# Sinkhorn rounds: another order of the four groups on VectorE and TensorE, all scaling by VectorE, two rounds in a loop pass

## The diff under test

Five things: GpSimd no longer spreads group 0 (VectorE does); in TensorE's order `turn(3)` stands ahead of `to_rows(1)` instead of behind it; in VectorE's order the three steps of a group (transpose, reciprocal, spread) are calls of their own and those of neighbouring groups are interleaved; the transpose signals a semaphore of its own (`turned`) instead of one shared chain; and the loops of TensorE and VectorE do two rounds in a pass, with TensorE's first round, which alone waits for `kt_scaled`, ahead of the loop.

```diff
--- before.py
+++ after.py
@@ -56,7 +56,6 @@
 GROUPS_S = 4
 TG = G // GROUPS_S
 TI = TG // BG
-BY_POOL = (0,)
 
 
 def sinkhorn(nc, io, consts, K, KT, u_last, v_last, early, x_n):
@@ -104,8 +103,8 @@
                                             "xt_in2", "xt_in3", "cr_in", "k_exp", "kt_exp", "ksums", "kinv_out",
                                             "sums_mm", "kinv_mm", "kt_scaled", "dve", "diffed", "u_read",
                                             "judged", "overs", "v_kept", "held", "seen", "kdone")}
-        v_mm, v_den, t_mm, v_ready, u_mm, inv_done, u_kept = (
-            mem.sem("s_" + n) for n in ("v_mm", "v_den", "t_mm", "v_ready", "u_mm", "inv_done", "u_kept"))
+        v_mm, v_den, t_mm, v_ready, u_mm, turned, inv_done, u_kept = (
+            mem.sem("s_" + n) for n in ("v_mm", "v_den", "t_mm", "v_ready", "u_mm", "turned", "inv_done", "u_kept"))
         u_ready = [mem.sem(f"s_u_ready{h}") for h in range(NG)]
         x_in = [s[f"x_in{c}"] for c in range(NG)]
         xt_in = [s[f"xt_in{c}"] for c in range(NG)]
@@ -192,9 +191,6 @@
                         pool.wait_ge(inv_done, i + h + 1)
                         pool.sem_inc(s["seen"], 1)
                         c.step(g.tensor_scalar(held_u[:, h, :], inv_u[:, h, :], 1.0 / EPS, 0.0, ALU.min, ALU.max))
-                        if h in BY_POOL:
-                            g.tensor_tensor(diagonal_u(h), held_u[:, h, :, None].broadcast_to([P, TG, BG]), r_blk[:, gs, :],
-                                            ALU.mult).then_inc(u_ready[h], NG)
                         g.tensor_tensor(u_hist[:, bass.ds(i * TG + 2 * G + h * TG, TG)], held_u[:, h, :], r_t[:, gs],
                                         ALU.mult).then_inc(u_kept, 1)
 
@@ -254,7 +250,7 @@
                                       start=i == 0, stop=i == TI - 1)
                     last.then_inc(u_mm, 1)
 
-                with nc.tensor.Fori(0, NG * ITERS, NG) as i:
+                def one_round(i, first):
                     pe.wait_ge(u_ready[0], i + 1)
                     to_columns(0)
                     pe.wait_ge(u_ready[1], i + 1)
@@ -270,19 +266,28 @@
                     pe.wait_ge(v_den, i + 3)
                     turn(2)
                     pe.wait_ge(v_ready, i + 1)
-                    pe.wait_ge(s["kt_scaled"], 1)
+                    if first:
+                        pe.wait_ge(s["kt_scaled"], 1)
                     to_rows(0)
-                    pe.wait_ge(v_ready, i + 2)
-                    pe.wait_ge(s["kt_scaled"], 2)
-                    to_rows(1)
                     pe.wait_ge(v_den, i + 4)
                     turn(3)
+                    pe.wait_ge(v_ready, i + 2)
+                    if first:
+                        pe.wait_ge(s["kt_scaled"], 2)
+                    to_rows(1)
                     pe.wait_ge(v_ready, i + 3)
-                    pe.wait_ge(s["kt_scaled"], 3)
+                    if first:
+                        pe.wait_ge(s["kt_scaled"], 3)
                     to_rows(2)
                     pe.wait_ge(v_ready, i + 4)
-                    pe.wait_ge(s["kt_scaled"], 4)
+                    if first:
+                        pe.wait_ge(s["kt_scaled"], 4)
                     to_rows(3)
+
+                one_round(0, True)
+                with nc.tensor.Fori(NG, NG * ITERS, 2 * NG) as i:
+                    one_round(i, False)
+                    one_round(i + NG, False)
 
             @block.vector
             def _(dve):
@@ -323,34 +328,50 @@
                     dve.wait_ge(s["v_kept"], i + NG)
                     v.reciprocal(diagonal_v(h), ps_t[h]).then_inc(v_ready, 1)
 
-                def rows(h, i, c):
+                def turn_back(h, i):
                     dve.wait_ge(u_mm, i + h + 1)
-                    c.step(v.transpose(den_u[:, h, 0:D], ps_u[h]))
+                    v.transpose(den_u[:, h, 0:D], ps_u[h]).then_inc(turned, 1)
+
+                def inverse(h, i):
+                    dve.wait_ge(turned, i + h + 1)
                     dve.wait_ge(u_kept, i + h + 1)
                     v.reciprocal(inv_u[:, h, :].rearrange("p (i q) -> p q i", q=BG),
                                  den_u[:, h, :].rearrange("p (q w) -> p q w", w=33)[:, :, 0:TG]
                                  .rearrange("p q (i a) -> p q i a", a=BG)[:, :, :, 0]).then_inc(inv_done, 1)
-                    if h not in BY_POOL:
-                        dve.wait_ge(inv_done, i + h + 1)
-                        v.scalar_tensor_tensor(out=diagonal_u(h), in0=inv_u[:, h, :, None].broadcast_to([P, TG, BG]), scalar=1.0 / EPS,
-                                               in1=r_blk[:, h * TG:(h + 1) * TG, :], op0=ALU.min, op1=ALU.mult).then_inc(u_ready[h], NG)
-
-                base = c.n
+
+                def spread(h, i):
+                    dve.wait_ge(inv_done, i + h + 1)
+                    v.scalar_tensor_tensor(out=diagonal_u(h), in0=inv_u[:, h, :, None].broadcast_to([P, TG, BG]), scalar=1.0 / EPS,
+                                           in1=r_blk[:, h * TG:(h + 1) * TG, :], op0=ALU.min, op1=ALU.mult).then_inc(u_ready[h], NG)
+
                 for h in range(NG):
                     scale_by_c(h)
                     invert(h, 0)
                 for h in range(NG):
-                    rows(h, 0, c)
-                with nc.vector.Fori(NG, NG * ITERS, NG) as i:
-                    c = Chain(dve, s["dve"], i + base)
+                    turn_back(h, 0)
+                    inverse(h, 0)
+                    spread(h, 0)
+                def one_round(i):
                     invert(0, i)
                     invert(1, i)
                     invert(2, i)
-                    rows(0, i, c)
+                    turn_back(0, i)
                     invert(3, i)
-                    rows(1, i, c)
-                    rows(2, i, c)
-                    rows(3, i, c)
+                    inverse(0, i)
+                    turn_back(1, i)
+                    spread(0, i)
+                    inverse(1, i)
+                    turn_back(2, i)
+                    spread(1, i)
+                    inverse(2, i)
+                    spread(2, i)
+                    turn_back(3, i)
+                    inverse(3, i)
+                    spread(3, i)
+
+                with nc.vector.Fori(NG, NG * ITERS, 2 * NG) as i:
+                    one_round(i)
+                    one_round(i + NG)
 
         with nc.Block() as block:
```

## The program it belongs to

```python
K = jnp.exp(-M / MU)
K = K / jnp.maximum(K.sum(axis=(-2, -1), keepdims=True), EPS)
def step(carry, _):                      # ITERS + 1 = 31 times
    u, u_prev, v = carry
    ...
    v_new = c_ / jnp.maximum(jnp.einsum('bnm,bnk->bmk', K, u), EPS)
    u_new = r_ / jnp.maximum(jnp.einsum('bnm,bmk->bnk', K, v_new), EPS)
    ...                                  # kept while u still moves by more than TOL
P = u * K * jnp.swapaxes(v, -2, -1)
```

## The kernel as it stood

| what | us |
|---|---|
| time, median of 3 runs | 566.47 |
| the profiled execution's own time | 565.14 |
| its span | 563.4 |
| Sinkhorn rounds after the first, start of one to start of the next | 4.60 |
| TensorE busy in 100 to 140 us (ten rounds are 46.0) | 39.28 of 40 |
| VectorE busy in the same stretch | 30.76 |
| ScalarE busy | 20.80 |
| GpSimd busy | 17.38 |
| granted TensorE clock there | 1.00 |

### Profiler output for the unedited kernel

One profiled execution on the slowest core, in us unless ns is written; L12 is line 12 of the kernel. 1 busy time (PEld: TensorE's weight loads), 2 busy tenths in 40 slices (PEclk: granted clock), 3 DMA queues, 4 the chain that ended last, 5 costly groups with the idle time before them and its releaser, 6 DMA issues. The chain is left out here.

```text
span 563.4 us, 24073 instructions
## 1 busy us (share of the span) xinstructions
PE 488.6 (87%) x8992; PEld 394.1 (70%) x8992; DVE 376.3 (67%) x1298; ACT 322.2 (57%) x784; POOL 188.3 (33%) x476
## 2 busy tenths in 40 slices
PE   0799999999959998999999877789999940999994
PEld 0688888888846634666665676578788830999994
DVE  4777777777768584666665438467999974355552
ACT  4555555555526863655554544578788840677772
POOL 3244444444430000000000047342576663245453
PEclk9999999999998999999999979699999985899998
DMA  9170000000000055943240020000011122333430
GB/s 245 60 243 0 0 0 0 0 0 0 0 1 1 2 132 131 342 88 81 67 86 1 1 78 3 1 2 1 21 49 49 53 91 81 85 103 102 115 102 17
DMA packets 24187, 34.33 MB, mean 61 GB/s; under 512 B 3616, under 2 KB 17957, under 8 KB 23752
## 3 DMA queue, kind: packets, MB, share of 16 engines
q1 hardware_dynamic: 21360, 27.23, 17.3%
q0 software_dynamic: 2784, 6.56, 3.3%
HBM read 25.98 MB, written 8.26 MB: 61 GB/s over the span
## 5 line engine op out<-in xcount | busy, mean ns | idle before, releaser
L253 PE MATMUL ps_g<-buf_b,v_pad 128*32 128x128 f32 x1984 | 69.5, 276 | 4.0 <-DVE v_pad L324 1.5
L239 PE MATMUL ps_g<-buf_a,u_pad 128*32 128x128 f32 x1984 | 70.3, 281 | 0.6 <-POOL u_pad L196 0.6
L215 ACT ACTIVATE den_v<-ps_g,floor 128x128 f32<-128x128 f32 x124 | 45.5, 368 | 44.1 <-PE ps_g L239 38.2
L253 PEld LDWEIGHTS ps_g<-buf_b,v_pad 128*32 128x32 f32 x1984 | 48.8, 110 | 16.0 <-DVE v_pad L324 12.6
L239 PEld LDWEIGHTS ps_g<-buf_a,u_pad 128*32 128x32 f32 x1984 | 49.9, 111 | 9.4 <-POOL u_pad L196 3.2
L1010 POOL MEMSET eps<- 128x1 f32 x1 | 0.1, 98 | 165.4 <-POOLq L551 165.4
L1752 POOL DMA_INDIRECT out<-yb,token_i x39 | 38.7, 992 | 49.0 <-DVE resid L1854 47.9
L618 PE MATMUL ps_h<-buf_c,up 128*128 128x512 f32 x96 | 50.3, 620 | 0.3
L324 DVE RECIPROCAL v_pad<-ps_g 128x32 f32<-128x32 f32 x124 | 38.0, 342 | 12.1 <-PE ps_g L245 12.0
L1322 POOL TENSOR_TENSOR vb<-vn,row_mask 128x1024 f32<-128x1024 f32 x16 | 30.2, 1890 | 43.3 <-PE ps_o L1401 23.0
L1775 PE MATMUL m_h<-xT,w_near 128*128 128x128 f32 x312 | 43.1, 283 | 0.0
(11 more groups left out here) (317 smaller groups left out, 1162.3 us busy)
## 6 DMA issues: line engine op xcount, KB each, us to landing
cw_b<-cw_d SPq DMA_DIRECT2D x16, 512.0 KB, 7.8
xt<-sorted_x SPq DMA_DIRECT2D x39, 136.0 KB, 2.2
w<-in_w SPq DMA_DIRECT2D x2, 2048.0 KB, 16.2
buf_a<-in_x SPq DMA_DIRECT2D x4, 512.0 KB, 6.0
buf_b<-in_x_t SPq DMA_DIRECT2D x4, 512.0 KB, 7.2
buf_d<-in_x_nt SPq DMA_DIRECT2D x1, 2048.0 KB, 9.1
sorted_x<-nobody SPq DMA_DIRECT2D x1, 1088.0 KB, 5.1
out<-yb,token_i POOLq DMA_INDIRECT x39, 2.7
```

The lines of the kernel that those rows point to most:

```text
L215: fn(den_v[:, h, :], ps_v[h], ACT.Relu, bias=floor[:]).then_inc(v_den, 1)
L239: last = mm(ps_v[h][32 * j:32 * j + 32, :], u_pad[:, h, j, 32 * i:32 * i + 32], K[:, t * D:(t + 1) * D], start=i == 0, stop=i == TI - 1)
L253: last = mm(ps_u[h][32 * c:32 * c + 32, :], v_pad[:, h, c, 32 * i:32 * i + 32], KT[:, b * N:(b + BG) * N], start=i == 0, stop=i == TI - 1)
```

## On the chip

The edit saved 2.5% of the run time.

The change made the kernel faster by far more than forecast: 553.19 us (median of 4, 549.99 to 553.56) against 566.5, a ratio of 0.9753 with a 95% interval of 0.9711 to 0.9795. The profiled execution took 553.06 us, its span is 551.3 us (563.4 before).

A forecast was written before the change was run, and what follows sets the result against it. TensorE was taken as nearly full in the rounds, idle only for v_pad (12.6 us) and u_pad (3.2). 0.05 us won plus up to 0.13 was taken as 0.12 a round, 30 rounds, 3.6 us: 562.9 us, range 559.0 to 566.8.

The forecast's parts named there:

- The step that failed: VectorE, transpose of group 0 to spread of group 1: 1.59 us, so to_columns(1) loads 0.05 us earlier a round.
- The second term: Start of the next round's rows: halved loop edges and an earlier v_pad(0) may add up to 0.13 us a round.
- The gap ahead of the rows of group 3 closes because turn(3) moves.: TensorE ahead of to_rows(3): moving turn(3) and its reciprocal forward closes the 0.34 us gap; not all reaches the end.
- A step that TensorE hardly waits for: Group 0's spread, moved off GpSimd: TensorE hardly waits for it; on VectorE it adds 0.11 us inside the chain.
- The rival it named: VectorE: reciprocal of turn(3) waits for ScalarE's den_v(3), spreads come 0.1 us later a round, 569.5 us; chance of slower 0.12.

## Looking back

### Why the prediction was wrong

The direction was right and the size was off by a factor of nearly four: 0.12 us a round was forecast, 3.6 us in all, and the rounds became 0.46 us shorter. Over 30 rounds, one stall of some 0.8 us in the first pass of the new loop included, that is 13.3 us; the first round ended 1.0 us later (its last spread at 26.95 us for 25.95), which leaves 12.3 us in the profiles. The time fell from 566.5 to 553.2 us and not to 562.9.

**The main cause.** VectorE's four groups of three dependent steps (transpose, reciprocal, spread) no longer run one behind the other but interleaved, so that VectorE works for another group while a result settles. With the steps put back in series in the kernel after, and all else kept, it took 569.0 us, 15.9 us more, which is above the kernel before. The profile shows the price of a dependent step in the kernel before: 0.29 to 0.35 us from the start of a transpose to the reciprocal that reads it, 0.31 us from that reciprocal to the spread. In the kernel after, a transpose is followed by another group's work after 0.20 to 0.24 us, a reciprocal by a transpose after 0.12 to 0.16. The new semaphore is not what does it: in the kernel with serial steps, which has it too, the distances are 0.35 and 0.31 us.

**What each part adds.** The 15.9 us are not all the price of a serial order. They hold the spread of group 0, which VectorE does in both kernels and which in series stands ahead of the reciprocal of group 3. Added one after another, the parts shorten the mean round so: turn(3) moved alone, from 4.607 to 4.523 us; VectorE's steps interleaved as well, with group 0 still spread by GpSimd, to 4.378; that spread moved to VectorE as well, to 4.163. Over 30 rounds these are 2.5, 4.4 and 6.5 us. (The kernels at 4.607 and 4.523 do one round in a loop pass, those at 4.378 and 4.163 two.) In another order the shares are others: moved to VectorE while the steps are still in series, the same spread makes the round longer, 4.750 us for 4.523.

**The step that failed: the length of VectorE's new chain.** The prediction walked from the transpose of group 0 to the spread of group 1, and summed seven start-to-start distances to 1.59 us: 0.28 for each transpose and each reciprocal of `v_pad`, 0.18 for an inverse, 0.11 for a spread. Measured, the same seven are 0.24, 0.25, 0.16, 0.24, 0.11, 0.12 and 0.21, 1.33 us from 124.49 to 125.82. The 0.28 and the 0.18 are distances of a kernel where the next instruction was held by something. Behind a transpose it was the reciprocal that reads it, 0.29 or 0.35 us later, which is the very latency that interleaving fills. The 0.18 us from an inverse to the reciprocal of `v_pad(3)` held a wait for the late turn of group 3, and became 0.12 as soon as that turn alone was moved in the kernel before; the 0.27 from there to the next transpose became 0.23. With the measured chain the columns of group 1 start 2.27 and 2.32 us after the rows of group 0, in turn, where they started after 2.61; the prediction had 0.05 us there for what is 0.29 to 0.34. The chain is then no longer what holds them: the weight loads from the rows of group 1 to the columns of group 3 run without a wait.

**The second term: the start of the next rows.** For the loop edges and an earlier `v_pad(0)` together the prediction allowed up to 0.13 us and took about half. The distance from the columns of group 3 to the rows of group 0 fell from 0.71 to 0.55 and 0.59 us. The cause is the same as above: VectorE ends its chain earlier and is there when the first turn comes. In the kernel before, the reciprocal of `v_pad(0)` started 0.71 us after the weight load of the first turn, in the kernel after 0.54 and 0.58 us. The halved loop edges add nothing to it: with one round in a pass the kernel took 551.3 us, no more than with two. The edge is not free, but it is hidden. In the kernel with VectorE's steps in series, where nothing hides it, every second round is 0.17 us longer. In the kernel after it shows by 0.04 us, and TensorE's wait for ScalarE ahead of `turn(3)` shrinks by as much, 0.17 for 0.21.

**"The gap ahead of the rows of group 3 closes because turn(3) moves."** It closes, but the turn is not the reason by itself. Moved alone in the kernel before, it left 0.20 of the 0.34 us and gained 0.4% (565.2 us), as VectorE comes to that reciprocal only behind its other work. Put back in the kernel after, it cost 3.0 us (556.2): once VectorE is early, the turn has to be early as well.

**"A step that TensorE hardly waits for", of GpSimd's spread of group 0.** True of the kernel before, where the columns of group 0 stood behind the late rows of group 3 and waited 3.2 us in 31 rounds. False of the kernel after: with that spread back on GpSimd, which needs 0.93 us from the inverse to the weights where VectorE needs 0.58, TensorE waited 0.29 us a round and the kernel took 557.8 us, 4.6 more. The prediction judged the move by the wait that the old profile showed, not by the one that would appear when the others closed.

**The rival it named**, that the reciprocal of group 3 would wait for ScalarE and hold VectorE, did not happen: in the kernel after that reciprocal starts 0.24 us behind the transpose ahead of it, with no idle time, though TensorE itself waits 0.17 to 0.21 us for ScalarE ahead of that turn. With the turn back behind the rows of group 1 (556.2 us) VectorE was held, 0.21 us a round, by TensorE's order and not by ScalarE.

**The parts need each other.** Interleaving alone, in the kernel before, gave 567.9 us, no gain, and rounds of 4.71 us where they had been 4.60. The turn alone gave 565.2. The early turn and the spread on VectorE, with serial steps, took 569.0. Interleaving with one of the two others gained, 556.2 us with a late turn and 557.8 us with GpSimd's spread. Only all three reach 4.14 us. What TensorE then still waits for is ScalarE: 6.0 us of the weight loads' waits in the rounds are for its `den_v`.

The Trainium skill, in "VectorE: DVE Perf Modes", section "The DRAIN you can't avoid", says that the next vector instruction does not start until the pipeline is empty, though one that is not held starts earlier, and that in its measurement of eight copies a semaphore after each cost nothing extra. If that last point held for these chains, interleaving could win nothing, and the kernel after would have taken about as long as before. The trace agrees with the earlier start: an instruction that does not read the reciprocal just ahead of it started 0.12 us behind it, before its recorded end at 0.21. It does not agree that a wait costs nothing: a spread that waits for that reciprocal started 0.31 us behind it. The measurement decides.

### What to carry to other kernels

When an engine does several short chains of dependent instructions, issue them interleaved: here 0.29 to 0.35 us between dependent steps became 0.12 to 0.24 between independent ones. Read the distances for such a sum only where the next instruction waits for nothing, and walk the whole loop again after each wait that closes, as a step that hardly anyone waits for in the old profile (GpSimd's spread, 0.93 us against 0.58) is the next limit in the new one. Test the parts of such a change by taking each out of the whole, not only by putting each in alone: alone, the early turn gave 0.4% and interleaving nothing, and all parts together gave 2.5%. A part can even change its sign with the others: the spread on VectorE made the round 0.23 us longer with serial steps and 0.22 us shorter with interleaved ones.

### What the runs showed of the hardware

In the first pass through the second copy of the round, TensorE stood idle for 0.63 us in the middle of `to_rows` with nothing to wait for, and 0.18 us more right behind:

```profile
34.17 0.36 PEld L249 LDWEIGHTS ps_g<-buf_b,v_pad 128*32 128x32 f32 x11 [0.63 <-issue]
34.71 1.25 PEld L235 LDWEIGHTS ps_g<-buf_a,u_pad 128*32 128x32 f32 x48 [0.18 <-issue]
```

In none of the later passes does this come back, and with one round in a pass it does not occur. With the spread of group 0 on GpSimd and two rounds in a pass there is one such idle time too, of 0.5 us. One instruction packet moved in the stretch from 31 to 36 us, beside 1,252 packets of data, and over the whole run the queue of those blocks moved 25 packets where it moved 22; that the idle time is the fetch of code is likely, not shown. The Trainium skill, in "Runtime: NRT & Kernel Launch", section "Instruction fetch mechanics", gives TensorE room for 128 KiB of instructions in blocks of 16 KiB and warns of a stall when a taken branch leaves what is loaded. The trace agrees so far as the two-round body, once run through, was never waited for again.
